# Finishing the last rows tile by tile, and another place for four loads between two layers

## What was changed

At the end of run 15 each of the four row tiles has a PSUM bank of its own. TensorE signals each tile's projection, VectorE does relu, addition and statistics by tile, each tile one step behind the next one's relu, and SyncE stores each normalised tile with a request of its own; before, two tiles shared a bank, the signal came after all four, addition and store were one instruction each, and GpSimd issued the store. Between the layers SyncE asks for the row tiles 24 to 27 of x3 ahead of the last old rows (y) of run 7 and the last adj set of run 8, not behind them.

```diff
@@ -999,6 +999,7 @@
         out_bank1 = [[upper[0], upper[1]], [upper[2], upper[3]]]
         out_bank3 = [[quad[:, 0, :], quad[:, 1, :]], [quad[:, 2, :], quad[:, 3, :]]]
         rows_bank = [upper[2], upper[3]]
+        last_banks = rows_bank + out_bank3[0]
 
         ident_made = shared.ident_made
         weights_loaded, w_in_loaded, late_loaded = sp.sem("weights_loaded"), sp.sem("w_in_loaded"), sp.sem("late_loaded")
@@ -1024,6 +1025,7 @@
         multiplied3, projected = sp.sem("multiplied3"), sp.sem("projected")
         outT_ready = [sp.sem(f"outT_ready{i}") for i in range(DH)]
         xs_loaded = [sp.sem(f"xs_loaded{i}") for i in range(XS_RING)]
+        last_projected, last_added, last_stored = sp.sem("last_projected"), sp.sem("last_added"), sp.sem("last_stored")
         rows_hi_ready, rows_lo_ready = sp.sem("rows_hi_ready"), sp.sem("rows_lo_ready")
         y_loaded, relu_ready, y_ready = sp.sem("y_loaded"), sp.sem("relu_ready"), sp.sem("y_ready")
         WEIGHT_LOADS = 3
@@ -1213,20 +1215,21 @@
             for r in range(RUNS):
                 layer, c = layer_and_chunk(r)
                 for n in range(SETS):
-                    if c == 0 and layer == 2 and n == 0:
-                        for m in range(24, 28):
-                            load_row_tile(2, m)
                     if c == 0 and n == Y_LOAD - 1:
                         for m in range(28, 32):
                             load_row_tile(layer, m)
                     if r == CHUNKS - 1:
-                        for m in range(4 * n, min(24, 4 * n + 4)):
+                        for m in range(4 * n, 4 * n + 4) if n < 6 else range(24, 28) if n == SETS - 1 else ():
                             load_row_tile(2, m)
                     if n == (SETS - 1 if r == CHUNKS - 1 else Y_LOAD):
                         load_y(layer, c)
                     if r + 1 < RUNS:
                         load_set(r + 1, n)
-            sync.wait_ge(out_stored, 16 * CHUNKS)
+            for t in range(CT):
+                sync.wait_ge(ln.norm_done, CT * (3 * CHUNKS - 1) + t + 1)
+                sync.dma_start(new_tiles[2][:, NT - CT + t, :], y[:, t, :]).then_inc(last_stored, 16)
+            sync.wait_ge(last_stored, 16 * CT)
+            sync.wait_ge(out_stored, 16 * (CHUNKS - 1))
 
         def gpsimd_program(pool):
             ln.constants(pool)
@@ -1275,7 +1278,8 @@
                     degrees()
             for C in range(CHUNKS - 1, 3 * CHUNKS):
                 ln.power(pool, C)
-                store(C)
+                if C < 3 * CHUNKS - 1:
+                    store(C)
 
         def turn_x(pe, u):
 
@@ -1397,10 +1401,13 @@
                 w = w2 if r < CHUNKS else w3
                 for t in range(CT):
                     for half in range(DH):
-                        last = pe.matmul(rows_bank[t // 2][:, t % 2 * D:(t % 2 + 1) * D],
-                                         outT[:, half, t * P:(t + 1) * P], w[:, half, :],
+                        rows = last_banks[t][:, 0:D] if r == RUNS - 1 else rows_bank[t // 2][:, t % 2 * D:(t % 2 + 1) * D]
+                        last = pe.matmul(rows, outT[:, half, t * P:(t + 1) * P], w[:, half, :],
                                          start=half == 0, stop=half == DH - 1)
-                last.then_inc(projected, 1)
+                    if r == RUNS - 1:
+                        last.then_inc(last_projected, 1)
+                if r < RUNS - 1:
+                    last.then_inc(projected, 1)
 
             def multiply_split(r, pair):
                 g = PAIRS * r + pair
@@ -1735,6 +1742,31 @@
                 add_relu(layer, c, range(CT))
                 add_old(layer, c)
                 ln.statistics(dve, y, CHUNKS * layer + c)
+
+            def finish_last(C):
+
+                dve.wait_ge(y_loaded, 16 * KEPT * (C + 1))
+                dve.wait_ge(y_ready, C)
+                for t in range(CT):
+                    dve.wait_ge(last_projected, t + 1)
+                    dve.tensor_scalar(relu[:, t, :], last_banks[t][:, 0:D],
+                                      inv_deg[1][:, NT - CT + t:NT - CT + t + 1], 0.0, ALU.mult, ALU.max)\
+                       .then_inc(relu_ready, 1)
+                    if t:
+                        last_row(C, t - 1)
+                last_row(C, CT - 1)
+                dve.wait_ge(ln.stats_done, CT * (C + 1))
+                for t in range(CT):
+                    dve.bn_aggr(ln.mean_var[:, t, :], ln.stats[:, t, :]).then_inc(ln.mean_done, 1)
+                dve.wait_ge(ln.mean_done, CT * (C + 1))
+                dve.tensor_scalar(ln.var_eps, ln.mean_var[:, :, 1], EPS, None, ALU.add).then_inc(ln.var_done, 1)
+
+            def last_row(C, t):
+
+                dve.wait_ge(relu_ready, CT * (C - CHUNKS) + t + 1)
+                dve.tensor_tensor(y[:, t, :], y[:, t, :], relu[:, t, :], ALU.add).then_inc(last_added, 1)
+                dve.wait_ge(last_added, t + 1)
+                dve.bn_stats(ln.stats[:, t, :], y[:, t, :]).then_inc(ln.stats_done, 1)
 
             def keep_w():
                 dve.wait_ge(w_turned, 1)
@@ -1824,7 +1856,7 @@
                     for k in rows_at(r, pair):
                         split_lo(k)
             keep_out(dve, dve.tensor_copy, 1, CHUNKS + RUNS - 1)
-            add_rows(2, CHUNKS - 1)
+            finish_last(3 * CHUNKS - 1)
             ln.normalise(dve, y, 3 * CHUNKS - 1)
 
     return (sync_program, gpsimd_program, tensor_program, scalar_program, vector_program), \
```

## The computation

```python
# layer 0: f = softmax(q k^T * SCALE + graph_bias * adj, masked by adj) v Wout + bout, 4 heads
# layer 1: f = softmax(leaky_relu(e_src + e_dst), masked by adj > 0) @ (x @ W)
d = adj.sum(axis=1) ** -0.5               # layers 2 and 3
# layer 2: f = (d[:, None] * adj * d[None, :]) @ x @ W.T + b
# layer 3: f = relu((d[:, None] * adj * d[None, :]) @ x @ W)
def _layernorm(x, axis=-1, eps=1e-5):
    m = jnp.mean(x, axis=axis, keepdims=True)
    v = jnp.var(x, axis=axis, keepdims=True)
    return (x - m) / jnp.sqrt(v + eps)
```

## The kernel as it stood

| what | us |
|---|---|
| median of 3 runs | 3099.38 (3098.26 to 3099.96) |
| profiled execution: own time, span | 3097.71, 3096.0 |
| TensorE busy in the span | 3000.0 (97%) |
| TensorE's idle time between 2722 and 3076 us | none that the waits show |
| last run's relu, four tiles (L1723), from 3081.13 | 1.66 |
| its addition of the old rows (L1730), from 3082.89 | 1.23 |
| its statistics, four tiles (L116), from 3084.15 | 1.41 |
| its store, 512 KB, from issue to landing | 3.4 |
| loads of 128 KB between 2684 and 2745 us, to landing: least, median, most | 1.9, 6.2, 10.5 |
| what the DMA engines moved, 2684 to 2692 us | 228 GB/s |

### Profiler output for the unedited kernel

How to read it: one execution, slowest core, us unless ns; L and a number is a source line. 1 busy time by engine, 2 the same in 40 slices (tenths; PEclk the granted TensorE clock), 3 DMA queues, 4 the chain that set the end, 5 groups by cost and what they waited for, 6 DMA issues and landing times.

```text
span 3096.0 us, 45333 instructions
## 1 busy us (share of the span) xinstructions
PE 3000.0 (97%) x16612; PEld 2169.4 (70%) x16612; DVE 2100.4 (68%) x3604; ACT 1896.8 (61%) x2705; POOL 874.4 (28%) x515
## 2 busy tenths in 40 slices
PE   8899999999999999999998899999999999999997
PEld 6677777777777777777776555555558888788886
DVE  6777777777677777777666987777636555565554
ACT  4677777777777777777775677777663333433332
POOL 2124422344124432344120355455501001000000
PEclk9999999999999999999999999999999999999999
DMA  6689899899889998998967233334078988989881
GB/s 188 143 170 186 184 193 168 177 184 195 177 166 178 192 196 165 176 186 190 180 110 286 87 123 144 136 122 149 22 173 213 217 197 204 220 192 217 198 203 48
DMA packets 721356, 530.49 MB, mean 171 GB/s; under 512 B 565488, under 2 KB 601328, under 8 KB 704752
## 3 DMA queue, kind: packets, MB, share of 16 engines
q1 hardware_dynamic: 677808, 440.54, 61.1%
q10 hardware_dynamic: 36288, 66.08, 11.7%
q0 software_dynamic: 7040, 20.98, 2.4%
HBM read 439.36 MB, written 88.08 MB: 170 GB/s over the span
## 4 chain that ended last, share of the span: by engine, by line
PE 82%; DVE 10%; issue 3%; DMA 2%; ACT 2%; POOL 1%; SPq 0%; DVEq 0%; POOLq 0%; ACTq 0%
PE at_score L529 15%; PE at_o L554 12%; PE gl_four L1375 12%; PE at_turn L541 11%; PE gl_quad L1425 7%; PE gl_quad L1426 7%; PE gl_quad L1427 7%; DVE at_probs L781 4%; PE gl_quad L1358 3%; PE at_mixed L563 2%; PE gl_four L1400 2%; DVE at_bias L747 2%; PE at_mixed L512 1%; DMA gl_early<-x 1%; DMA gl_first_weights<-in_adj 1%
## 5 line engine op out<-in xcount | busy, mean ns | idle before, releaser
L781 DVE CUSTOM_DVE_ANT_0 at_probs<-at_score,at_bias 128x1024 f32<-128x1024 f32 x509 | 621.6, 1221 | 388.4 <-PE at_score L529 385.3
L668 ACT ACTIVATE at_pT<-at_turn 128x1024 f32<-128x1024 f32 x512 | 521.8, 1020 | 276.2 <-PE at_turn L541 274.6
L529 PE MATMUL at_score<-at_kT,at_q 128*128 128x512 f32 x2036 | 610.0, 421 | 35.4 <-DVE at_maxima L781 35.4
L659 ACT ACTIVATE at_probs<-at_probs,at_minus_max 128x1024 f32<-128x1024 f32 x512 | 586.1, 1145 | 63.5 <-DVE at_minus_max L786 62.7
L455 POOL TENSOR_SCALAR at_masked<-at_bias 128x512 bf16<-128x512 f32 x240 | 483.1, 2033 | 443.1 <-DMA at_bias<-in_adj 342.9
L554 PE MATMUL at_o<-at_pT,at_values 128*64 128x256 f32 x4096 | 498.3, 385 | 0.0
L541 PE MATMUL at_turn<-all_ident,at_probs 128*128 128x128 f32 x4096 | 489.0, 272 | 0.0
L541 PEld LDWEIGHTS at_turn<-all_ident,at_probs 128*128 128x128 f32 x4096 | 462.3, 140 | 35.5 <-issue 1.5
L1375 PE MATMUL gl_four<-gl_early,gl_first_wh 128*128 128x512 f32 x1024 | 462.3, 594 | 4.7 <-ACT gl_early L1493 4.7
L529 PEld LDWEIGHTS at_score<-at_kT,at_q 128*128 128x128 f32 x2036 | 351.1, 189 | 153.3 <-DVE at_maxima L781 83.5
L1518 ACT ACTIVATE gl_split<-gl_units 128x1024 fp32r<-128x1024 f32 x256 | 264.0, 1056 | 279.3 <-PE gl_quad L1427 279.3
(11 more groups left out here) (122 smaller groups left out, 2970.7 us busy)
## 6 DMA issues: line engine op xcount, KB each, us to landing
gl_units<-adjT SPq DMA_DIRECT2D x512, 256.0 KB, 7.7
at_bias<-in_adj SPq DMA_DIRECT2D x128, 512.0 KB, 6.6
at_probs<-in_adj SPq DMA_DIRECT2D x256, 256.0 KB, 5.1
adjT<-at_probs SPq DMA_DIRECT2D x1024, 64.0 KB, 4.5
gl_first_weights<-in_adj SPq DMA_DIRECT2D x32, 2048.0 KB, 8.2
at_values<-v_heads ACTq DMA_DIRECT2D x252, 256.0 KB, 4.9
gl_early<-x SPq DMA_DIRECT2D x160, 128.0 KB, 2.6
x<-gl_early POOLq DMA_DIRECT2D x64, 128.0 KB, 2.7
```

Source lines behind the costliest of these rows:

```text
L529: last = pe.matmul(place[:, at], q[:, q_place(h), part, t * P:(t + 1) * P], kT[:, h, col:col + BANK], start=part == 0, stop=part == 1)
L659: act.activation(part, part, ACT.Exp, bias=minus_max[:, k, t:t + 1], scale=1.0, accum_out=sums[:, k, t, pp:pp + 1]).then_inc(prob_ready, 1)
L668: act.activation(pT[:, j % PT_SLOTS, :], turn_bank[j % 2][:], ACT.Copy).then_inc(pT_ready, 1)
L781: dve.tensor_tensor_reduce(out=ring[:, place_in_ring(u, pp), t, :], in0=place[:], in1=bias[:, t, at], scale=SCALE, scalar=LOWEST, op0=ALU. ...
```

## A guess before measuring

Two places were taken to set the end: TensorE's stall and low clock at layer 3's start, and the program's end. Gains of 7.1 + 2.8 = 9.9 us gave 3089.5 us, range 3086 to 3094.

## Measured

The edit hardly moved the run time (-0.33%).

| | before | changed |
|---|---|---|
| median of 6 runs each, us | 3099.67 (3098.26 to 3101.32) | 3089.61 (3086.95 to 3090.66) |
| ratio, 95% interval | | 0.9967 (0.9956 to 0.9977) |
| profiled execution: own time, span, us | 3097.71, 3096.0 | 3087.50, 3085.8 |

A forecast was written before the change was run, and what follows sets the result against it.

The forecast's parts named there:

- The stall and the clock: Start of layer 3: TensorE's 4.35 us idle and 2.77 us more for twelve matmuls at clock 0.50 both go, 7.1 us.
- the split: Start of layer 3: ScalarE's split of adj, wanted by TensorE at 2697.2 us, is ready near 2695.5.
- The delay is one of bytes in the queues: x3's row tile 24, requested 3.7 us sooner with 1.5 MB less ahead (6.5 us at 230 GB/s), lands near 2692.2.
- Nothing is given back: Layer 3: y and adj set come later but aren't wanted for 10 us; opposite case 3102 us, slower given 0.01.
- The vector work by tile: End: first tiles' work runs under the projection; of 4.3 us behind it about 2.7 stay, with more waits, 1.5 us gained.
- The store: End: last 128 KB, asked for near 3087.5, lands at 3089.6 instead of 3092.4 us; the end gains 2.8 in all.

## Review

### Why the prediction held, and where a term of it was off

**The cause.** Most of the gain is one stall that is gone. ScalarE takes its work in order, and its splitting of adj stood behind x3's row tile 24, which was still under way: 9.7 us from request to use. TensorE ran out of split adj for 4.35 us, and came back at half clock. With the loads reordered and nothing else changed, the run (512 output rows) at the start of the last layer took 48.48 us from one copy of an output by ScalarE to the next, where it had taken 55.93, and everything behind it took what it took before, 328.91 us to the last output. The other 4.3 us came from the last 20 us of the program, where the stretch from the last output copy to the end took 15.04 us instead of 19.39 with that part changed alone; 2.55 us of them came with SyncE and not GpSimd issuing the last store.

**The stall and the clock, forecast 7.1 us (4.35 idle, 2.77 for twelve matmuls at clock 0.50).** Held: from one output copy to the next the stage took 7.44 us less in the changed kernel and 7.45 less with the order changed alone. Four traces with the old order have 55.73 to 56.09 us for it, so the gain is 7.2 to 7.6. The 0.3 us above the forecast lie in the sixteen matmuls of the projection behind the twelve: the first of them were slow too, and together they took 3.61 us before and 3.26 after, a piece that the sum left out. The forecast had the split ready some 1.7 us before TensorE would want it. With the row tiles asked for behind the old rows but ahead of the 1 MB adj set, and nothing else changed, they came 4.8 us sooner than before and not the full way, and TensorE still never stopped there, so the change had room to spare. The Trainium skill (TensorE: Matmul & The Clock Gate, Part 1: The HAM clock gate) has two levels, 1.2 and 2.4 GHz, and an idle TensorE falling to the lower; here the trace agrees, with a granted clock of 1.00 up to the idle time, 0.50 behind it, and 0.43 us between matmuls where it had been 0.23.

**The delay is one of bytes in the queues.** The forecast let x3's row tile 24 land 6.5 us sooner (2692.2 for 2698.7), the price of 1.5 MB at 230 GB/s; the 3.7 us by which the request comes sooner are not added to it. Held: counted from ScalarE's copy of the last output of the layer before, x3's row tile 24 landed 7.0 us behind it in the kernel before, 2.1 behind it with the 1 MB set moved behind the tiles, and 0.4 ahead of it in the changed kernel, with the 512 KB of the old rows (y) moved as well. That is 4.8 and 7.3 us sooner, where 230 GB/s would make 1 and 1.5 MB 4.4 and 6.5. The differences to the forecast are within the scatter: in three more traces with the old order it landed 7.1 to 8.1 us behind the copy.

**Nothing is given back.** The old rows (y) and the adj set were asked for later, and TensorE did not wait for them: the other seven blocks of 512 output rows took 328.9 us in every trace, with either order, all within 0.01 us.

**The vector work by tile, forecast 1.5 us.** It held: it gave 1.73, as the normalising began 8.99 us after ScalarE's last copy of an output, and not 10.72. How much of it is the banks, the signals or the operations by tile was not taken apart.

**The store: the term that was mis-sized.** The forecast made the last bytes land 2.8 us sooner, the vector work included, and let the end of the program follow the landing as before. By the profile the last landing came 3.2 us sooner, 12.6 instead of 15.8 us after the last copy, and the end followed it after 2.5 us and not 3.6. The end gave 4.28 in all, 1.5 more than forecast; of the 2.8 forecast 1.3 were the store's, and the store gave 2.55. What the forecast had wrong is where a store's price lies. It counted the overlap of four stores with the normalising; but in single runs with vector work and banks as before, four stores by SyncE took 6.08 us from the normalising to the end and a single one by SyncE 6.12, against 8.67 by GpSimd. The overlap was worth nothing here, for four stores' last bytes were out sooner but the end followed them later. The engine that issues was worth all 2.55: with SyncE the bytes start 0.7 us sooner behind the same event, and the program ends about 1.9 us sooner behind the last of them. The Trainium skill (DMA: Bandwidth & Descriptors, Specifications) puts the first byte at about 1 us by the GpSimd path and 0.6 by SyncE's, 0.4 apart; here the trace has the first byte 1.3 and 0.9 us after the start of the request, which agrees in the difference, and 1.6 and 0.9 after the end of the last normalising, as GpSimd took 0.3 us longer to begin its request. Why the end follows GpSimd's last byte later (4.1 against 2.2 us) was not isolated and stays open: it may be the completion of its store or the closing of its queue.

**The time agrees better than the sum.** By stages the change is worth 7.44 + 4.28 = 11.7 us, the forecast was 9.9 and the medians differ by 10.1, with 7 to 14 us inside the interval. The work ahead of the change reached the same point between 2691.8 and 2697.4 us in seven traces, and in the changed kernel's trace 1.5 us later than in that of before. The excess of the stages over the forecast (1.8 us) and that scatter are of one size, and that the forecast came within 0.1 us of the median is partly luck.

### What to carry to other kernels

Where an engine that works in order waits for one small load, look at what was asked for ahead of it in the same queues: moving the load ahead of bytes that nobody needed yet cost nothing here, and with TensorE behind it the stall was paid a second time in half clock, 4.35 us and then 2.77. At the end of a program whose last store GpSimd issues, try SyncE for it before cutting it in pieces. And measure small changes stage by stage between marks of the trace: where whole times of one kernel scattered over 9 us, the stages at the end repeated to 0.1 us, and the one with the stall to 0.4.

### What the runs showed of the hardware that was not expected

A longer idle time of TensorE here did not cost more. It idled 4.35, 4.54, 5.03 and 5.52 us in the four traces with the old order, and the run from copy to copy took 55.93, 55.74, 55.73 and 56.09 us. The matmuls behind the longest idle time, and the busy times of one stretch (columns as in the result) in the kernel before and then in that trace:

```profile
2704.38 0.80 PE L1430 MATMUL gl_quad<-gl_split,gl_rows_hi 128*128 128x512 f32 x1 [5.52 <-DVE gl_split L1711]
```

```profile
2707.00:2710.00 3.00, 3.00 (x15) 2.60 (x14) 0.00 (x0) 1.06 (x1) 0.00 (x0) 0.91 0.68 148
```

```profile
2707.00:2710.00 3.00, 3.00 (x12) 2.44 (x12) 0.38 (x1) 2.71 (x4) 0.00 (x0) 0.79 0.93 199
```

A mean granted clock of 0.91 is 0.50 up to about 2707.5 and 1.00 behind it, and 0.79 is 0.50 up to about 2708.3. So after 4.35 us of idle time the matmuls were slow for 6.0 us, from 2701.53, and after 5.52 us for 3.9, from 2704.38: what the longer wait lost, the sooner return of the clock gave back.

A store of 512 KB by SyncE and four of 128 KB, whose bytes began about 1 us sooner, ended the program equally late (6.12 and 6.08 us from the normalising): the last bytes left 0.7 us sooner, and 2.85 us instead of 2.15 then passed to the end.
